# First groups of an expert layer worked on inside the units of the causal attention before it

### What does this kernel compute?

```python
h = concat([tok(x), txt], axis=1)                    # stages 1 and 2
h = h + L0_attn(layernorm(h))
h = h + L0_ffn(layernorm(h))                         # 16 experts, relu
h = h + L1_attn(layernorm(h))                        # causal attention
h = h + L1_ffn(layernorm(h))                         # 8 experts, gelu

def L1_attn(x):                                      # softmax over the queries of each key
    s = softmax((q @ k.T - (1 - triu(ones, 1)) * 1e10) * scale, axis=1)
    return s @ v

def L1_ffn(x):
    probs = softmax(x @ gate_w + gate_b)
    cw = probs kept at the two largest of the 8, 0 elsewhere
    return sum_e cw[:, e] * (gelu(x @ W1[e] + b1[e]) @ W2[e] + b2[e])
```

### Which lines change?

The end of the stage between the causal attention and the second expert layer is taken out, and the expert layer's loops begin at group 0. The norm of groups 0 to 3, the turning and logits of groups 0 to 2, the gating of groups 0 and 1 (of group 2 the bias alone) and the turned gates of group 0 are done in the units of the attention's third and fourth batches, through functions `between` that each engine calls once a unit (TensorE once in two units). Their norm uses the statistics instruction, 64 elements at a time (32 tiles), and GpSimd applies it (32 operations). After the last scores TensorE does the hidden matmuls of runs 0 to 3, and ScalarE the gelu of runs 0 and 1, before the last output is turned. The last key tile of a batch (24, with 4 units) comes second, so that the output's last, 96-wide chunk is complete early and its bank (7) is free for the new work. Buffers are laid out anew so that the new work's tiles do not overlay the attention's.

```diff
+                FROM = 0
...
+            READY = 0 if norms else 4
+            HIDDEN_READY = 2 if norms else 4
             def live(s):
                 return 0 <= s < NSUP
+            def ln_live(s):
+                return READY <= s < NSUP
+            def ahead(u, x, n):
+                g, r = divmod(u - GATES_UNIT - x, AHEAD_PERIOD)
+                return g if r == 0 and 0 <= g < n else None
...
+                def between(u):
+                    g = ahead(u, 2, LEAD)
+                    if g is not None:
+                        if g == 0:
+                            e.wait_ge(Z["o_added"], (B - 1) * SPB + 1)
+                        if g == LEAD - 1:
+                            e.wait_ge(S["g_copied"], at["g_copied"] + 1)
+                        xt_turn(g)
+                    g = ahead(u, 6, LEAD)
+                    if g is not None:
+                        logits(g)
+                    if ahead(u, 16, 1) is not None:
+                        e.wait_ge(S["dve"], bias_done(1))
+                        gates_turn(0)
...
+            def ready_stats(e, k, first, n):
+                st, (m, tiles_) = near_st, ready_half(k)
+                if k == 0 and first == 0:
+                    e.wait_ge(Z["o_added"], 2 * SPB)
+                for i in range(first, first + n):
+                    last = e.bn_stats(st[:, i, :], H[:, tiles_[i], :])
+                return last
+            def ready_moments(e, ch, k, part):
+                st, m = near_st, near_mom[k]
+                if part == 0:
+                    ch.mark(e.tensor_tensor(m[:, 0, :], st[:, :, 1], st[:, :, 4], ALU.add))
+                    ch.mark(e.tensor_tensor(m[:, 1, :], st[:, :, 1], st[:, :, 4], ALU.subtract))
+                    ch.link(e.tensor_tensor(m[:, 2, :], st[:, :, 2], st[:, :, 5], ALU.add))
+                else:
+                    ch.link(e.scalar_tensor_tensor(out=m[:, 1, :], in0=m[:, 1, :], scalar=D / 4.0, in1=m[:, 1, :],
+                                                   op0=ALU.mult, op1=ALU.mult))
+                    ch.link(e.tensor_tensor(m[:, 2, :], m[:, 2, :], m[:, 1, :], ALU.add))
+                    e.tensor_scalar(m[:, 3, :], m[:, 2, :], 1.0 / D, LN_EPS, ALU.mult, ALU.add).then_inc(S["ln_var"], 1)
+            def ready_deviation(e, k):
+                v = near_mom[k][:, 3, :]
+                e.wait_ge(S["ln_var"], k + 1)
+                e.activation(v, v, ACT.Sqrt).then_inc(S["ln_std"], 1)
+            def ready_factors(e, ch, k):
+                m = near_mom[k]
+                e.wait_ge(S["ln_std"], k + 1)
+                ch.link(e.reciprocal(m[:, 3, :], m[:, 3, :]))
+                e.scalar_tensor_tensor(out=m[:, 4, :], in0=m[:, 0, :], scalar=-0.5, in1=m[:, 3, :],
+                                       op0=ALU.mult, op1=ALU.mult).then_inc(S["ln_set"], 1)
+            def ready_scale(e, g):
+                k = g * SUP // (READY * SUP // 2)
+                m, tiles_ = ready_half(k)
+                e.wait_ge(S["ln_set"], k + 1)
+                for t in range(g * SUP, (g + 1) * SUP):
+                    i = t - tiles_[0]
+                    last = e.tensor_scalar(Y[:, t, :], H[:, t, :], m[:, 3, i:i + 1], m[:, 4, i:i + 1], ALU.mult, ALU.add)
+                last.then_inc(S["ln_done"], 1)
...
+                def between(u):
+                    if u == READY_UNIT + 14:
+                        for k in range(2):
+                            ready_deviation(e, k)
+                    g = ahead(u, 4, LEAD)
+                    if g is not None:
+                        copy_xt(g)
+                    g = ahead(u, 10, LEAD - 1)
+                    if g is not None:
+                        exponents(g)
+                    if ahead(u, 17, 1) is not None:
+                        copy_gates(0)
...
+                def between(u):
+                    k, part = divmod(u - READY_UNIT, 6)
+                    if 0 <= k < 2:
+                        if part < 4:
+                            last = ready_stats(e, k, part * 4, 4)
+                            if part == 3:
+                                ln_ch.link(last)
                         else:
-                            gating_after(s, x)
-                ends["dve"] = at["dve"] + gate_ch.n
-
-            def c_gpsimd(e):
+                            ready_moments(e, ln_ch, k, part - 4)
+                    if u == READY_UNIT + 16:
+                        for k in range(2):
+                            ready_factors(e, ln_ch, k)
+                    for x, n, step in ((8, LEAD, "bias"), (8, LEAD - 1, "shift"), (11, LEAD - 1, "probs"), (12, LEAD - 1, "first"),
+                                       (13, LEAD - 1, "second"), (14, LEAD - 1, "set")):
+                        g = ahead(u, x, n)
+                        if g is not None:
+                            if g == 0 and step == "bias":
+                                e.wait_ge(S["place_set"], at["place_set"] + 1)
+                            gate_step(e, gate_ch, g, step)
...
+                def rest():
+                  if norms:
+                    e.wait_ge(S["place_set"], at["place_set"] + 1)
+                  else:
+                    e.wait_ge(Z["o_added"], B * SPB)
...
-        UNITS, FIRST, LASTU, MULTI = [], [], [], []
+        UNITS, FIRST, LASTU, MULTI, TILE, TURN = [], [], [], [], [], []
         for i in range(B):
-            for j in range(TPB):
+            for j in (0, TPB - 1, *range(1, TPB - 1)):
                 FIRST.append(len(UNITS))
+                TILE.append(i * TPB + j)
+                TURN += [len(TILE) - 1] * (SPB if j == 0 else j // SUP + 1)
                 UNITS += [(i, j, s) for s in (range(SPB) if j == 0 else range(j // SUP + 1))]
                 LASTU.append(len(UNITS) - 1)
                 MULTI.append((MULTI[-1] if MULTI else 0) + (LASTU[-1] > FIRST[-1]))
...
+        READY_UNIT = TURN_GROUP[1] + 2
+        LAST_GROUP = [(CHUNK_END[i][SPB - 1] + LAGU) // 2 * 2 for i in range(B)]
+        GATES_UNIT = LAST_GROUP[B - 1] + 6
+        AHEAD_PERIOD = 8
+        READY_TILE = min(t for t in range(T) if FIRST[t] >= READY_UNIT + 16)
...
+                if 0 <= t - READY_TILE < 4:
+                    f1["ready_scale"](e, t - READY_TILE)
+                if t == (B - 1) * TPB + 2:
+                    e.wait_ge(Z["s_ready"], BATCH_END[B - 2] + 1)
+                    f1["set_places"](e)
...
                         attend(u)
+                        if u == NU - 1:
+                            hidden(2)
+                            hidden(3)
                         if u in BATCH_END:
-                            turn_out(BATCH_END.index(u))
-
-        def a1_scalar(e):
+                            for c in range(SPB - 1):
+                                turn_out(BATCH_END.index(u), c)
+                        if u + LAGU - 2 in LAST_GROUP:
+                            turn_out(LAST_GROUP.index(u + LAGU - 2), SPB - 1)
+                if n == NU:
+                    e.wait_ge(Z["exp_ready"], NU)
+                    hidden(0)
+                    hidden(1)
+                between(n)
...
+            for n in range(2):
+                act(n)
+            for c in range(SPB - 1):
+                copy_out(B - 1, c)
...
-            a1_scalar(e)
-            stage_end(e, 4)
-            f1["c_scalar"](e)
+            between, act, rest = f1["c_scalar"](e)
+            a1_scalar(e, between, act)
+            rest()
```

More of the change, by code:

```diff
@@ L888, in ffn @@
             st = ExitStack()
-            XT = sb(f"{name}_XT", [P, NSUP * BANK], F32, st)
+            AHEAD = 0 if norms else 2
+            wb_ahead = [sb(f"{name}_wb{j}", [P, QUAD, BANK], F32, st) for j in range(AHEAD)]
+            if norms:
+                XT = sb(f"{name}_XT", [P, NSUP * BANK], F32, st)
             LG = sb(f"{name}_LG", [P, SUP, E], F32, st)
@@ L904, in ffn @@
             total = [sb(f"{name}_total{j}", [P, BANK], F32, st) for j in range(2)]
-            wb = [sb(f"{name}_wb{j}", [P, QUAD, BANK], F32, st) for j in range(WB_SLOTS)]
+            wb = wb_ahead + [sb(f"{name}_wb{j}", [P, QUAD, BANK], F32, st) for j in range(AHEAD, WB_SLOTS)]
             cs = [sb(f"{name}_cs{j}", [P, 4, SUP], F32, st) for j in range(2)]
@@ L1041, in turn_out @@
                     mm.then_inc(S["y_turned"], 1)
[L1043 to L1066, removed]
@@ new lines, in rest @@
+                def rest():
+                    for s in range(FROM, NSUP + 1):
+                        if norms and s == 0:
+                            hidden(0)
+                            hidden(1)
+                        for x in range(0, E, 2):
+                            if live(s):
+                                n = s * E + x
+                                for m in (n + 2, n + 3):
+                                    if HIDDEN_READY <= m < runs:
+                                        hidden(m)
+                                if not norms and n == 0:
+                                    e.wait_ge(Z["o_added"], B * SPB)
```

(155 more changed lines are left out.)

116 lines of the change are left out of this document (61 added, 55 removed).

### What does the profiler show before the change?

How to read it: one execution, slowest core, us unless ns; L and a number is a source line. 1 busy time by engine, 2 the same in 40 slices (tenths; PEclk the granted TensorE clock), 3 DMA queues, 4 the chain that set the end, 5 groups by cost and what they waited for, 6 DMA issues and landing times. The chain is left out here.

```text
span 1725.7 us, 24759 instructions
## 1 busy us (share of the span) xinstructions
PE 1523.4 (88%) x8288; PEld 667.8 (39%) x8288; DVE 1170.4 (68%) x2510; ACT 1031.4 (60%) x1776; POOL 758.7 (44%) x772
## 2 busy tenths in 40 slices
PE   0999976988857999999999699989999898699998
PEld 0666655644532333333333343333333333333333
DVE  4466668877737687777777446656666565688785
ACT  1444445766724677777777335655556555688875
POOL 3666773556504556556656102121121212356555
PEclk9999989989979999999999789999999999799999
DMA  9544011000007456655554000000000000455665
GB/s 233 109 80 80 2 58 42 1 1 1 1 22 154 100 125 137 133 125 125 129 137 106 1 1 0 1 1 1 1 1 0 1 1 1 94 117 121 141 129 120
DMA packets 92180, 113.64 MB, mean 66 GB/s; under 512 B 42809, under 2 KB 48657, under 8 KB 90769
## 3 DMA queue, kind: packets, MB, share of 16 engines
q1 hardware_dynamic: 84664, 107.14, 28.9%
q10 hardware_dynamic: 3288, 4.80, 0.9%
q0 software_dynamic: 4096, 0.07, 0.2%
HBM read 92.92 MB, written 8.78 MB: 59 GB/s over the span
## 5 line engine op out<-in xcount | busy, mean ns | idle before, releaser
L1345 POOL TENSOR_TENSOR f_total<-f_total,f_term 128x512 f32<-128x512 f32 (+1 forms) x286 | 365.4, 1278 | 326.1 <-DVE f_term L1319 309.9
L1169 ACT ACTIVATE f_hid<-bank,bias 128x1024 f32<-128x1024 f32 (+1 forms) x312 | 326.3, 1075 | 88.4 <-PE bank L1018 86.4
L1018 PE MATMUL bank<-f_XT,f_w 64*128 64x512 f32 (+1 forms) x1248 | 315.8, 617 | 26.2 <-ACT f_hid L1169 26.2
L2439 DVE TENSOR_REDUCE a_nm<-bank 128x1 f32<-128x1024 f32 (+5 forms) x220 | 221.7, 1020 | 157.7 <-PE bank L2270 76.2
L2366 ACT ACTIVATE a_prb<-bank,a_nm 128x1024 f32<-128x1024 f32 (+5 forms) x220 | 209.4, 953 | 185.8 <-DVE a_nm L2439 184.9
L1030 PE MATMUL bank<-f_hid,f_w 128*64 128x512 f32 (+1 forms) x1248 | 293.4, 591 | 0.2 <-DVE f_term L1319 0.2
L1319 DVE SCALAR_TENSOR_TENSOR f_term<-bank,bias,f_wb 128x512 f32<-128x512 f32 (+1 forms) x286 | 205.6, 725 | 108.4 <-PE bank L1030 95.0
L2270 PE MATMUL bank<-a_QT,a_KT 64*128 64x512 f32 (+4 forms) x848 | 211.9, 571 | 27.4 <-ACT a_prb L2366 25.3
L2208 POOL TENSOR_SCALAR a_vs<-Y,a_fc,a_tot 128x64 f32<-128x64 f32 x192 | 72.6, 393 | 316.2 <-DVE a_tot L2419 310.1
L2301 PE MATMUL bank<-a_prb,a_vs 128*64 128x512 f32 (+4 forms) x848 | 180.2, 532 | 0.3 <-POOL a_vs L2208 0.3
L1018 PEld LDWEIGHTS bank<-f_XT,f_w 64*128 64x128 f32 x1248 | 104.9, 188 | 172.4 <-ACT f_hid L1169 91.5
(11 more groups left out here) (292 smaller groups left out, 2089.7 us busy)
## 6 DMA issues: line engine op xcount, KB each, us to landing
f_wb<-f_gates_dram SPq DMA_DIRECT2D x156, 512.0 KB, 6.8
edge_cells_dram<-blank ACTq DMA_DIRECT2D x4, 1024.0 KB, 10.2
img_row<-img_col SPq DMA_DIRECT2D x4, 841.0 KB, 12.6
img_col<-img_col SPq DMA_DIRECT2D x4, 840.8 KB, 8.8
img_row<-img_col SPq DMA_DIRECT2D x4, 826.5 KB, 15.7
img_col<-in_x_dram SPq DMA_DIRECT2D x4, 784.0 KB, 8.1
edge_cells<-edge_cells_dram SPq DMA_DIRECT2D x3, 1024.0 KB, 8.0
out_dram<-H SPq DMA_DIRECT2D x9, 256.0 KB, 10.4
```

The source lines that it names most:

```text
L1018: mm = e.matmul(hidden_bank[n % 2][:, h, 0:w], w1[h * D:(h + 1) * D, x, :], XT[h * D:(h + 1) * D, s * BANK:s * BANK + w], start=True, stop ...
L1169: e.activation(hid[n % HR][:, :, 0:w], hidden_bank[n % 2][:, :, 0:w], func, bias=bcol(name + "_b1", x)).then_inc(S["act_done"], 1)
L1345: e.tensor_tensor(total[s % 2][:, 0:w], total[s % 2][:, 0:w], term[k % TR][:, 0:w], ALU.add).then_inc(S["summed"], 1)
L2439: e.tensor_reduce(nm[t % RT][:, s:s + 1], src, axes, ALU.max, negate=True).then_inc(Z["max_ready"], 1)
```

### How fast was the old version?

| what | before |
|---|---|
| time, median of 3 (lowest to highest) | 1728.93 us (1726.7 to 1730.29) |
| profiled execution: its time, its span | 1727.51 us, 1725.7 us |
| PE (TensorE) busy | 1523.4 us, 88% |
| DVE (VectorE) busy | 1170.4 us, 68% |
| ACT (ScalarE) busy | 1031.4 us, 60% |
| POOL (GpSimd) busy | 758.7 us, 44% |
| mean granted TensorE clock, share of full speed | 0.957 |

### What was expected?

The prediction took TensorE to bound the attention, with a serial chain of norm, logits and gates behind it. Removing the chain saves 31 us, less 13 given back, leaving 18: 1711 us, range 1702 to 1722.

### Did it help?

Change in run time: -0.91%.

| what | before | after |
|---|---|---|
| time, median (lowest to highest) | 1728.93 us (1726.22 to 1730.29, 5 runs) | 1712.06 us (1708.12 to 1715.67, 5 runs) |
| profiled execution: its time, its span | 1727.51 us, 1725.7 us | 1714.7 us, 1712.9 us |
| PE, DVE, ACT, POOL busy | 1523.4, 1170.4, 1031.4, 758.7 us | 1521.7, 1168.9, 1023.6, 764.4 us |
| mean granted TensorE clock | 0.957 | 0.961 |

The ratio of the times is 0.9909, 95% interval 0.9888 to 0.9929: faster by 0.7% to 1.1%. The busy times hardly move: almost the same work lies elsewhere (only the norm's statistics of the first groups come from another instruction).

What follows compares the result with a forecast made beforehand.

Steps and rivals of the forecast that it cites:

- The gain of the gap: Between attention and experts: with the serial chain gone, the third output pair starts near 1473 instead of 1504.6, 31 us earlier.
- the run-in of the expert layer: Behind the last scores: exponential wait 2.5 us, hidden runs, last products 5.6, copies, turns and adds about 5, then outputs.
- The give-back: In the attention's units: moved work returns 13 to 14 us, 9 from half of VectorE's and ScalarE's part, 4.5 from TensorE.
- VectorE's inserts: In the attention's units: 32 statistics and about 40 small operations, some 16 us, half counted as lost.
- ScalarE's square root: In the attention's units: a square root with a table load each way, 2.6 us, half counted as lost.
- TensorE's own turning and logits: In the attention's units: three groups, 4 to 5 us at full clock, counted whole as 4.5 us.
- stalls of a few tenths of a us in every unit: In the attention's score chain: an insertion stalls TensorE by what exceeds a slack of a few tenths of a us per unit.
- The new order of the key tiles by itself: Follow-up rival, attention's end: the shorter tail carries a good part of the gain, 1720 to 1725 us; no chance given.
- The hidden matmuls and gelus pulled forward: Follow-up rival, attention's end: they keep TensorE's clock up; without them 1725 us or more; no chance given.
- TensorE's clock was low in it: Follow-up rival, gap behind the attention: the fallen clock made its cost; kept up, 1718 us or less; no chance given.
- GpSimd's scalings delay the products: In the attention's units: four bursts of eight scalings delay single products by 8 us more.
- the prediction's slower case: In the attention: full stalls (16 + 5 + 4.5 us) plus 8 us make 33 against 31, about 1732 us; chance slower 0.03.

### Why was the prediction right?

**The main cause.** The change is faster because a serial chain (norm, turning, logits and expert choice of the first groups of tiles) no longer stands between the attention and the experts. Before, 33.8 us passed from the first turning of the attention's last output to the first output matmul of the experts; after, 2.8 us. With the moved work left out of the attention's units altogether, the stretch from the first score to the third output pair was 26.9 us shorter than before, so that is what the gap was worth; with it in the units, 14.6 us are left in the trace (469.2 against 483.8 us), and the difference, 12.3 us, is what the units give back. The timed medians say 16.9 us in all, of 24.4 us with the moved work left out (1704.58 us against 1728.93); they carry a scatter of some us from the stages before, which the stretches leave out.

**The time and the direction were right**: 1711 us was forecast, 1712.06 measured. That the two lie so close is partly luck: two terms were off and their errors partly cancel, and by the trace the change brought 14.6 us where 18 had been forecast.

**The gain of the gap was put too high.** The prediction set the third output pair at 1473 instead of 1504.6, 31 us earlier. With the moved work left out it started at 1477.3, and the gain is 26.9 us. The mis-sized term is the run-in of the expert layer: the prediction added up waits, products, turns and adds to the outputs, and the first output pair came 14.7 us behind the last scores (1453.0 to 1467.74); but the third pair follows the first by 9.6 us even then (1467.74 to 1477.31), with one gelu behind an exponential and two table loads.

**The give-back was put a little too high, and it is made up otherwise.** 13 to 14 us were forecast, 12.3 measured by stretches. VectorE's inserts were counted at 16 us, of which half would stall TensorE. They do take 16.0 us in the trace, but with all of them but the bias step left out of the units 4.9 us came back, less than a third. ScalarE's square root with its two table loads, of which the prediction counted half of 2.6 us, was worth 2.8 us: with a copy in its place, the third batch fell from 114.2 to 111.4 us. TensorE's own turning and logits, forecast at 4.5 us, take 5.4 us in the trace (2.0 and 3.4). The three add to 13.1 us, a little over the 12.3, as each was taken alone.

**What the prediction had not seen** is how the inserts cost: not only by stalls of a few tenths of a us in every unit, but in a few single places, followed by a low clock. Of the 12.3 us, TensorE's idle time makes up only 2.8 us (17.1 against 14.3 us in the last two batches). Its busy time makes up 9.5; with the 5.4 us of turning and logits taken off, some 4 us are left for the low clock, an estimate from these rows. In the third batch alone, with two of the falls, the same 483 matmuls took 105.4 us instead of 102.4. TensorE stood 2.06 us behind the square root's table loads, its granted clock then fell to 0.50, and four score matmuls took 2.08 us instead of 1.13. The clock fell three times in the profiled execution, twice beside VectorE's inserts and once behind ScalarE's; without VectorE's inserts one fall was left, without the table loads that one was gone, and without the moved work there was none.

**The rivals.** The new order of the key tiles by itself changes nothing (ratio 0.9996, 0.9986 to 1.0005). The hidden matmuls and gelus pulled forward across the end of the attention change nothing in the trace (14.4 us without them, 14.7 with them, from the last score to the first output), and the clock stays at 1.00 there without them; the medians, 1715.96 against 1712.06 us, have overlapping intervals. That the gap cost so much because TensorE's clock was low in it was not settled by a run: 45 extra matmuls in the gap of the kernel before did not lift the clock. They also did not lengthen the gap, so it was not bound by TensorE, and TensorE's pieces on its chain can have lost no more than 3.6 us to the clock. That GpSimd's scalings delay the products, 8 us in the prediction's slower case, does not show: in the whole execution TensorE's products wait 1.3 us for GpSimd, and 1.3 us with the moved work left out. The meeting of the engines at the stage's end, which the change also takes out, was not run by itself; in the trace before, 0.5 us pass between the attention's last addition and the norm's first operation (1463.26 to 1463.74).

The Trainium skill, page "ScalarE: Activation LUTs", section "What ACT_TABLE_LOAD costs", gives about 1283 ns for a load and about 2.66 us for every switch of the table set with the drain. The trace agrees on the load (1283 ns) and not on the switch: two switches, from the first load to the first exponential behind the second, take 2.93 us together (1284.89 to 1287.82), with the two square roots in it. The measurement decides.

### What carries over to other kernels?

A serial prologue of small operations between two dense stages is worth moving into the stage before it even when that stage has little slack: here closing a gap worth 26.9 us cost 12.3 us inside. To make the move cheaper, look for the few inserts that open one long stall in the loop (a switch of the function table, five chained operations between two maxima) rather than at the sum of their busy times. When times scatter by some us, compare stretches between fixed points of the traces.

### What did the runs show of the hardware?

In a loop in which TensorE is busy about 90% of the time (63.4 of the 70 us from 1256 to 1326), one stall of 2.06 us (1287.0 to 1289.08) was followed by a granted clock of 0.50, half of full speed and the lower of its two levels, until past 1292. The clock also fell at 1275, behind a wait of 1.05 us at the end of a stretch with 3.64 us busy in 5, and at 1425, behind a wait of 1.77 us (1422.30 to 1424.07). In the gap of the kernel before, with extra matmuls put into it, the clock fell to 0.50 between 1468 and 1469 and stayed there although they kept TensorE busy for 4.40 us of the 5 from 1470 to 1475; it came back only when the expert matmuls had begun, in the stretch 1490 to 1495 (0.76).
